# Attention's last halves in an order of their own, their scatter moved among the experts, and matrices split per chunk

### What is the reference?

```python
def layer(x, adj, ...):                      # x (8, 2048, 256), f32
    x = x + gnn(layernorm(x), adj, W, a)     # h = x W; softmax over adj of leaky_relu(s1_i + s2_j); elu(att @ h)
    f = layernorm(x)
    rh = relu(f @ router_w1 + router_b1)     # (256 -> 128)
    p = softmax(rh @ router_w2 + router_b2)  # 6 experts
    top_w, top_i = top_k(p, 2)
    weights = softmax(top_w)
    h1 = relu(f @ expert_w1[e] + b1[e]);  h2 = relu(h1 @ expert_w2[e] + b2[e])
    out_e = h2 @ expert_w3[e] + b3[e]        # all 256 x 256
    return x + sum over the two chosen e of weights * out_e
```

### Which lines change?

The loop of the first stage ends with the attention. What is left of A13, A14 and A15 then follows in an order written out for each engine, with six projection banks where there were two, and with the transposes and router products of the last three quads (of 512 tokens each) in banks that have become free; VectorE normalises the last four quads. The rows of A14 and A15 and their places stay in a buffer that both stages see, and GpSimd scatters them at the beginning of the second stage. The plan gives a count to each chunk, and the load of a chunk that holds such rows waits until they have landed. Only the six matrices of layer 3 are split ahead; the inner ones stay plain, and VectorE splits them when a chunk takes them. The two small biases are loaded at the start.

```diff
+LAST = HALVES - 1
+LATE = 2 * (HALVES - 2)
+LATE_QUADS = 2 * HALVES - LATE
 # attend_stage
+        def z_of(n):
+            first = LAST * HT
+            return (z + acc)[(n - first) % 6] if n >= first else z[n % 2]
+        def banks_of(n):
+            return {LATE + 1: acc[0:2], LATE + 2: acc[2:4], LATE + 3: z}.get(n, (X0, X1))
+        def rows_of(n):
+            return late[:, n - LATE, :, :] if n >= LATE else xrow[:, n % XRING, :, :]
 # sync
-            for G in range(ENDING):
+            for G in range(HALVES):
...
+                        for x in range(EXPERTS):
+                            sp.dma_start(raw(x), A["w"][2][x]...).then_inc(raw_in[x], 16)
+            store(LAST - 1, 1)
+            sp.wait_ge(group_done, STEPS * 4)
+            for x in range(EXPERTS):
+                for l in range(2):
+                    sp.dma_start(inner[:, x, l, :, :], A["w"][l][x]...).then_inc(inner_in, 16)
             sp.wait_ge(pad_ready, 1)
             sp.dma_start(A["lists"][IDLE:LIST_ROWS, :]..., pad).then_inc(pads_saved, 16)
-            sp.wait_ge(plan_ready, 1)
+            store(LAST, 0)
+            store(LAST, 1)
+            sp.wait_ge(plan, PL_ENDS)
             for x in range(EXPERTS):
                 end = sp.value_load(ends_i[0:1, x:x + 1], ...)
                 sp.dma_start(A["lists"][bass.ds(end, CHUNK), :]..., pad).then_inc(pads_saved, 16)
+            sp.wait_ge(inner_in, 16 * 2 * EXPERTS)
+            sp.wait_ge(plan_ready, 1)
             sp.wait_ge(pads_saved, 16 * (EXPERTS + 1))
 # gpsimd
+            scatter(LATE // 2 - 1)
             for i in range(XRING):
-                pool.wait_ge(scattered[i], rows_scattered(2 * HALVES - 1 - (2 * HALVES - 1 - i) % XRING))
+                pool.wait_ge(scattered[i], rows_scattered(LATE - 1 - (LATE - 1 - i) % XRING))
 # tensor, after the loop
+            router_logits(LAST - 2, 1)
+            for tile in range(4):
+                project(LAST, tile)
+            turn_rows(LAST - 1, 0)
+            for tile in range(4, HT):
+                project(LAST, tile)
+            router_hidden(LAST - 1, 0)
+            count_ranks(LAST - 2)
+            router_logits(LAST - 1, 0)
+            turn_rows(LAST - 1, 1)
+            router_hidden(LAST - 1, 1)
+            turn_rows(LAST, 0)
+            router_logits(LAST - 1, 1)
+            router_hidden(LAST, 0)
+            turn_rows(LAST, 1)
+            router_logits(LAST, 0)
+            router_hidden(LAST, 1)
+            pe.wait_ge(route, (LAST - 2) * ROUTES + R_BASE)
+            count_ranks(LAST - 1)
+            router_logits(LAST, 1)
+            pe.wait_ge(route, (LAST - 1) * ROUTES + R_BASE)
+            count_ranks(LAST)
 # vector, after the loop (its order cut)
+            def normalise_late(g, h):
+                n = g * 2 + h
+                dve.wait_ge(nmr2_ready, n + 1)
+                dve.wait_ge(group_done, STEPS * 4)
+                for u in range(QUAD):
+                    tile = h * QUAD + u
+                    done = dve.tensor_scalar(rows_of(n)[:, u, 0:FEAT], xres[:, g % 2, tile, :], rstd2[:, tile:tile + 1],
+                                             nmr2[:, tile:tile + 1], ALU.mult, ALU.add)
+                done.then_inc(xn_late, 1)
+            def last_lower(x):
+                dve.wait_ge(whi_ready, x + 1)
+                dve.tensor_tensor(last_lo[:, x, :, :], raw(x), last_hi[:, x, :, :].bitcast(F32), ALU.subtract
+                                  ).then_inc(wlo_ready, 1)
...
+            dve.scalar_tensor_tensor(t.late_i[:, :], past, 1.0, owners, ALU.add, ALU.subtract).then_inc(plan, 1)
...
 # expert_stage, sync
+                behind = [sp.value_load(t.late_i[0:1, bass.ds(c * PAIR + h, 1)], min_val=1, max_val=2) for h in range(PAIR)]
                 for h in range(PAIR):
+                    waits_apart(sp, load_passed, (late_done, behind[h]))
                     sp.dma_start(rows[:, s, h, :, :], ...)
 # expert_stage, gpsimd
+            pool.sem_inc(late_done, 1)
+            for g in range(LATE_QUADS // 2):
+                for u in range(HT):
+                    for k in range(TOPK):
+                        pool.indirect_dma_start(
+                            A["lists"], bass.IndirectOffsetOnAxis(ap=late_pos[:, g, u, k:k + 1].bitcast(U32), axis=0),
+                            late[:, g * 2 + u // QUAD, u % QUAD, :], None, bounds_check=LIST_ROWS - 1
+                            ).then_inc(late_scattered, 16)
+            pool.wait_ge(late_scattered, 16 * LATE_QUADS * QUAD * TOPK)
+            pool.sem_inc(late_done, 1)
 # expert_stage, vector
             def take_matrices(c, s, h, e, part):
-                cur, whole = ((cur_hi, all_hi), (cur_lo, all_lo))[part]
+                whole = inner[:, bass.ds(e, 1), :, :, :].squeeze(1)
                 if h == 0 and part == 0:
                     at_least(dve, z_ready, (c - 1) * ZC)
-                dve.tensor_copy(cur[:, s, h, :, :, :], whole[:, bass.ds(e, 1), 0:2, :, :].squeeze(1).bitcast(F32)
-                                ).then_inc(cur_ready, 1)
+                if part == 0:
+                    dve.tensor_copy(cur_hi[:, s, h, :, :, :], whole).then_inc(cur_ready, 1)
+                else:
+                    dve.wait_ge(cur_ready, (c * PAIR + h) * 2 + 1)
+                    dve.tensor_tensor(cur_lo[:, s, h, :, :, :], whole, cur_hi[:, s, h, :, :, :].bitcast(F32), ALU.subtract
+                                      ).then_inc(cur_ready, 1)
```

More of the change, by code:

```diff
@@ L195, in attend_stage, with raw @@
         s_raw = X1[:, 256:256 + 2 * BT].rearrange("p (t s) -> p t s", s=2)
-        lg = X0[:, 0:QUAD * 8].rearrange("p (u e) -> p u e", e=8)
         rk = X1[:, 0:(HT + 1) * EXPERTS]
[L199 to L203, removed]
+        inner = inner_matrices(t.plain)
+        last_hi, last_lo = last_matrices(t.arena)
+        late, late_pos = late_rows(t.plain)
+        def raw(x):
+            return xbuf[:, x // 2, x % 2 * KF:(x % 2 + 1) * KF, :] if x < 4 else xT[:, x - 4, :, :]
         spare = t.bytes[:, :].bitcast(F32)
         LISTS = TOKENS // CHUNK
-        taken = [RAWS * KF * FEAT]
+        taken = [0]
         ADD_BLOCKS = -(-CHUNKS // (2 * PAIR))
@@ L226, in attend_stage @@
         starts_expert = piece("c", c=CHUNKS)
+        xTr2 = piece("k i", k=KF, i=QW)
+        rh2 = piece("i", i=QW)
+        full_start, filled, fulls, limits = (piece("e", e=EXPERTS) for _ in range(4))
+        more_full = piece("e m", e=EXPERTS, m=LISTS)
+        past = piece("c", c=CHUNKS)
         issued = piece("s c", s=2, c=4 * ADD_BLOCKS)
@@ L288, in attend_stage @@
         scattered = [sem(f"scattered{i}") for i in range(XRING)]
-        raw_in = [sem(f"raw_in{i}") for i in range(RAWS)]
+        raw_in = [sem(f"raw_in{i}") for i in range(EXPERTS)]
+        inner_in = sem("inner_in")
+        biases_in = sem("biases_in")
+        xn_late = sem("xn_late")
+        full = sem("full")
         whi_ready = sem("whi_ready")
@@ L322, in rows_scattered, with parts_of, xTr_of, rh_of @@
             return (n // XRING + 1) * 16 * QUAD * TOPK
+        def rows_of(n):
[3 more added lines that the diff above has]
+            return (z + acc)[(n - first) % 6] if n >= first else z[n % 2]
+        def parts_of(n):
+            if n < 2 * LAST:
+                return e, pos_part
+            pair = (r_row, q)[n - 2 * LAST]
+            return tuple(pair[:, i, :].rearrange("p (u f) -> p u f", u=QUAD) for i in range(2))
+        def banks_of(n):
+            return {LATE + 1: acc[0:2], LATE + 2: acc[2:4], LATE + 3: z}.get(n, (X0, X1))
+        def xTr_of(n):
+            return xTr2 if n > LATE and (n - LATE) % 2 else xTr
+        def rh_of(n):
+            return rh2 if n > LATE and (n - LATE) % 2 else rh
+        def logits_of(n):
+            return banks_of(n)[0][:, 0:QUAD * 8].rearrange("p (u e) -> p u e", e=8)
+        def pos_of(g):
+            return late_pos[:, g - LATE // 2, :, :] if g * 2 >= LATE else pos[:, g % 2, :, :]
         def arriving(G):
@@ L397, in _ @@
                         load_adj(piece)
[L398 to L401, removed]
+                    if s == 0 and G == LAST:
+                        sp.wait_ge(glo_ready, BATCH * 4)
+                        sp.wait_ge(s_ready, BATCH * (BT // 2))
+                        for x in range(EXPERTS):
+                            sp.dma_start(raw(x), A["w"][2][x].rearrange("(k p) f -> p k f", p=P)).then_inc(raw_in[x], 16)
                     if s == 0 and G % 2 == 0 and 0 < G < HALVES:
@@ L447, in _ @@
                         load_x(bn, 3)
[L448 to L453, removed]
+            store(LAST - 1, 1)
+            sp.wait_ge(group_done, STEPS * 4)
+            for x in range(EXPERTS):
+                for l in range(2):
+                    sp.dma_start(inner[:, x, l, :, :], A["w"][l][x].rearrange("(k p) f -> p k f", p=P)).then_inc(inner_in, 16)
             sp.wait_ge(pad_ready, 1)
```

(253 more changed lines are left out.)

190 lines of the change are left out of this document (96 added, 94 removed).

### Where does the old version spend its time?

How to read it: one execution, slowest core, us unless ns; L and a number is a source line. 1 busy time by engine, 2 the same in 40 slices (tenths; PEclk the granted TensorE clock), 3 DMA queues, 4 the chain that set the end, 5 groups by cost and what they waited for, 6 DMA issues and landing times. The chain is left out here.

```text
span 1897.4 us, 30863 instructions
## 1 busy us (share of the span) xinstructions
PE 1711.0 (90%) x8828; PEld 1413.2 (74%) x8829; DVE 1492.4 (79%) x3428; ACT 1282.0 (68%) x2130; POOL 779.0 (41%) x577
## 2 busy tenths in 40 slices
PE   4999999899899999999999951699999999999995
PEld 3777778678677777777778731588888888888884
DVE  5999787888888888798799653587777777787873
ACT  3358576585675775685696560487878787878784
POOL 0000004412421430341244246167676676767675
PEclk9999999999999999999999965799999999999998
DMA  7642324234233243334322344366666665657564
GB/s 250 219 153 94 105 87 155 98 109 148 79 131 125 81 149 117 101 125 133 100 82 89 126 137 164 113 103 110 118 101 122 99 124 97 124 97 125 97 101 49
DMA packets 156875, 224.57 MB, mean 118 GB/s; under 512 B 14448, under 2 KB 131824, under 8 KB 156784
## 3 DMA queue, kind: packets, MB, share of 16 engines
q1 hardware_dynamic: 103936, 151.85, 25.4%
q0 software_dynamic: 52848, 71.61, 21.5%
HBM read 131.53 MB, written 91.87 MB: 118 GB/s over the span
## 5 line engine op out<-in xcount | busy, mean ns | idle before, releaser
L546 PE MATMUL acc<-arena 128*128 128x512 f32 x3072 | 779.7, 405 | 65.5 <-DVE arena L847 61.4
L546 PEld LDWEIGHTS acc<-arena 128*128 128x128 f32 x3072 | 570.1, 189 | 219.6 <-DVE arena L847 73.7
L498 POOL DMA_INDIRECT lists<-xrow,pos x256 | 306.0, 1195 | 638.3 <-DVE xrow L1047 564.2
L1379 POOL DMA_INDIRECT out<-bytes,token x280 | 461.0, 1646 | 226.9 <-DVE bytes L1544 130.3
L681 ACT ACTIVATE arena<-q,faint 128x1024 fp32r<-128x1024 f32 x256 | 294.4, 1150 | 228.4 <-DVE q L840 227.3
L840 DVE SCALAR_TENSOR_TENSOR q<-r_row,bent,bytes 128x1024 f32<-128x1024 f32 x256 | 325.4, 1271 | 1.9 <-DMA r_row<-row_terms 1.6
L847 DVE SCALAR_TENSOR_TENSOR arena<-q,faint,arena 128x1024 fp32r<-128x1024 f32 x256 | 326.3, 1275 | 0.0
L1530 DVE TENSOR_TENSOR a_lo<-relu,a_hi 128x512 fp32r<-128x512 f32 x280 | 194.0, 693 | 101.5 <-ACT a_hi L1462 90.7
L1460 ACT ACTIVATE relu<-ps_a,bias 128x512 f32<-128x512 f32 x280 | 193.4, 691 | 62.2 <-DVE bias L1497 38.8
L1462 ACT ACTIVATE a_hi<-ps_a,bias 128x512 fp32r<-128x512 f32 x280 | 192.1, 686 | 0.0
L1425 PE MATMUL ps_y<-arena,a_hi 128*128 x1120 | 185.3, 287 | 0.0
(11 more groups left out here) (171 smaller groups left out, 2388.8 us busy)
## 6 DMA issues: line engine op xcount, KB each, us to landing
bytes<-lists SPq DMA_DIRECT2D x70, 520.0 KB, 4.9
xbuf<-x SPq DMA_DIRECT2D x56, 512.0 KB, 4.2
xres<-x SPq DMA_DIRECT2D x32, 512.0 KB, 5.0
xrow<-adjT SPq DMA_DIRECT2D x32, 512.0 KB, 4.4
out<-xres SPq DMA_DIRECT2D x32, 512.0 KB, 3.0
xT_tok<-xT SPq DMA_DIRECT2D x56, 256.0 KB, 3.5
r_row<-row_terms SPq DMA_DIRECT2D x16, 512.0 KB, 4.5
bytes<-L_ffn_expert_w SPq DMA_DIRECT2D x18, 256.0 KB, 4.8
```

What stands on the lines that cost most here:

```text
L498: pool.indirect_dma_start(A["lists"], bass.IndirectOffsetOnAxis(ap=pos[:, g % 2, u, k:k + 1].bitcast(U32), axis=0), xrow[:, n % XRING, u % ...
L546: done = pe.matmul(acc[a][:, :], gs[:, s, cols], ps[:, n % PRING, ins], start=(s == 0 and i == 0), stop=(s == SLOTS - 1 and i == 2), skip_ ...
L1379: pool.indirect_dma_start(A["out"], bass.IndirectOffsetOnAxis(ap=token[:, s, h, u:u + 1].bitcast(U32), axis=0), y[:, s, h, u, :], None, bo ...
```

### How fast was the old version?

| | us |
|---|---|
| median of 3 runs | 1905.38 (1905.28 to 1907.54) |
| the profiled execution, its own time | 1899.09 |
| its span in the profile | 1897.4 |
| last attention matmul ends | 1082.0 |
| PE busy between 1150 and 1200 | 1.13 |
| PE busy of 20 us, 1300 to 1320 (experts) | 19.86 |
| DVE, ACT, POOL busy in the same 20 us | 15.32, 16.14, 14.10 |

### What was expected?

The change was taken to act between the last attention product and the steady expert turns, where TensorE already waits for VectorE. Terms -46 + 18 + 25 = -3 gave 1902 us, range 1889 to 1917, chances 0.46 faster, 0.22 same, 0.32 slower.

### What happened to the run time?

The kernel now needs 0.92% more time.

The change made the kernel slower: 1924.4 us (median of 4 runs, 1923.9 to 1924.6) against 1906.5 us before (1905.3 to 1908.7), a ratio of 1.0092 with a 95% interval of 1.0075 to 1.011. The profiled execution took 1924.3 us, span 1922.2 us. That of the kernel before took 1899.1 us, 7.4 us under its own median, so the two spans differ by 24.8 us where the medians differ by 17.9.

What follows compares the result with a forecast made beforehand.

Steps and rivals of the forecast that it cites:

- the ending would save 46 us: Between attention's last product and the first expert product: first product near 1159 instead of 1205.5 us, estimated gain 46 us.
- GpSimd's 32 late issues would cost one stall of about 18 us: Start of the expert stage: GpSimd, scattering first, is free some 49 us in, where the first add stood 28 us in.
- the time without the stall: Case in which the late scatter costs no stall in the expert stage: time near 1886 us.
- the subtraction has no slack behind it: Expert turns: 1.23 us subtraction replaces 0.69 us copy while TensorE already waits; 0.7 to 0.8 us a turn, 25 us.

### Why was the prediction wrong?

The prediction was 1902 us, a small gain; the kernel took 1924.4 us. The main cause is two losses. The first turn's row load waited 40.8 us for the late scatter, the rows of A14 and A15 that the change writes only after the first stage: with the experts numbered in reverse, so that the first list has full chunks without late rows, the changed kernel took 1895.5 us. And a subtraction of 1.22 us in place of a copy of 0.69 us, twice in each of 34 turns, cost 29 us: with a copy in its place, which doesn't make the low part but keeps the rest of the work, it took 1895.1 us. With both edits it took 1864.6 us, 2.1% under the kernel before. The first loss is the one that the prediction lacked.

- **That the ending would save 46 us.** This is the step that failed. It was forecast that projections, router, plan and padding would be through so early that the first expert product comes 77 us after attention's end, where it came 123.4 us after. In the changed kernel it came 116.9 us after, a gain of 6.5 us. The engines' work was followed rightly: with the experts in reverse the product came 77.5 us after. What was left out is the data. The change lets a chunk's load go ahead of the late scatter only if the chunk holds no late rows. The first list has 965 rows that are not late, and the first turn takes 1024. A wait whose value is computed at run time was taken as passed.
- **That GpSimd's 32 late issues would cost one stall of about 18 us before the third turn.** As the kernel stands there was none, since the first turn itself started late: when the first output rows were ready GpSimd had been idle for 29.28 us. The mechanism was right for a first turn that doesn't wait: with the experts in reverse VectorE waited 9.98 us for the first turn's adds, and the expert stage grew by 12.3 us. So the gain of 46 us and its stall could not be had apart, and both were conditional on the first list. (By the prediction's own terms the time without the stall is 1884 us, not 1886.)
- **That the subtraction has no slack behind it and costs 0.7 to 0.8 us a turn, 25 us.** Right in kind and nearly in size: TensorE's wait for the split rows rose from 0.34 to 1.32 us a turn, and fell to 0.41 us with the copy. The expert stage was 28.9 us shorter with the copy, 0.85 us a turn. Over the same 128 x 1024 elements the copy took 0.69 us and the subtraction 1.22 us. The page "VectorE: DVE Perf Modes" of the Trainium skill says, under "What auto-detection actually checks", that an operation with a single source may run at double rate where source and destination are in on-chip memory, and that one with two sources may do so only where every tensor is 16-bit. The trace agrees.
- **Left out: an address.** The prediction gave no term to it. The change sets the tile of the two biases aside ahead of the large buffers. In the kernel before this alone shortened the expert stage from 669.1 to 660.9 us (1899.5 us in all, 0.35% faster), with 392 ns instead of 396 for a matmul. So the expert stage's +21.2 us is 29 us of subtraction less 8 us of this. Which address does it, and how, was not tried.
- **Left out: attention itself, 10.1 us later in the profile.** Its loop is the same in both. In the profiles compared, the granted clock of TensorE fell to 1.2 from 2.4 GHz for short stretches in attention, eight of them after and three before (one twice as long counts as two), and 12 products that took 3.01 us took 4.39 us in one of them:

```profile
78.85 3.01 PE L546 MATMUL acc<-arena 128*128 128x512 f32 x12
```

```profile
79.52 4.39 PE L612 MATMUL acc<-arena 128*128 128x512 f32 x12
```

  The first row is of before, the second of after. In the stretches of 10 to 15 us around such a place the changed kernel's granted clock was 0.83 to 0.90 of full speed where the kernel before had 1.00:

```profile
195.00:205.00 10.00, 10.00 (x52) 8.67 (x50) 1.33 (x3) 0.14 (x1) 0.00 (x0) 0.83 0.57 171
```

```profile
195.00:205.00 10.00, 10.00 (x65) 8.98 (x65) 2.66 (x5) 0.02 (x1) 0.00 (x0) 1.00 0.67 210
```

  (busy time of PE, weight loads, DVE, ACT, POOL, then the clock; first after, then before). In all eight profiles the end of attention goes with the number of these stretches between 50 and 1080 us: 3 of them and 1082.0 us (before), 5 and 1087.4 or 1087.6, 7 and 1090.2, 8 and 1090.8, 1092.1 or 1092.2, 12 and 1095.2. With the bias loads taken away from the start attention ended at 1095.2 us, so those loads are not the origin. The tile's place is no likely origin either: the kernel before with the tile moved ends attention 8.7 us later in its profile, and yet its median is 7.6 us shorter than that of the kernel before on the same chip, about what its expert stage explains. The profiled execution of before was 7.4 us faster than its median and faster than all 31 others that were timed (1900.6 to 1913.8 us). So most of the 10.1 us probably lies in which execution was profiled; that last step is argued, not shown. What decides how often the clock falls stays open.

For the medians the sum is: -6.5 for the ending, +29 for the subtraction, -8 for the address, which is +14.5 of the 17.9 us measured. The remaining 3 us are not assigned to a cause; the spread of attention's end is larger than they are. Against the forecast of -3 us, the ending saved 39.5 us less, the stall of 18 us did not come, the subtraction cost 4 us more, the address gave 8 us, and 3 us are the unassigned ones. The miss is only 22 us because the stall that did not come and the address, neither of them foreseen, hid more than half of the 39.5 us.

### What carries over to other kernels?

When a wait's value is computed from data, look at the data: the first item behind it is the one that decides whether an early start happens, and its order can often be chosen. Before a step is moved into a loop, find in the waits which engine is just in time there: where TensorE already waited 0.34 us in every turn, 0.85 of the 1.06 us that VectorE's work grew by were paid, 34 times. A gain at a seam is only kept if the engine that took over the moved work is free again when the next stage needs it.

### What did the runs show of the hardware?

The mean time of a 128 x 512 f32 matmul went from 396 to 392 ns when a tile of 96 bytes a partition was moved ahead of the other buffers, and the expert stage from 669.1 to 660.9 us. In attention, whose TensorE is busy for some 95% of the time (965.8 of 1020 us between 60 and 1080 us), the granted clock still fell to half for short stretches, 3 to 12 of them in eight profiles, and the end of the same loop lay between 1087.4 and 1095.2 us in five kernels that share it, later with more stretches.
